# Three of the last quarter's token tiles go through all experts, unsorted

## Chip, cores and metric

One core of a Trainium2 chip runs the whole program. The metric is the device time in microseconds of one execution; a median over several executions is given where there are several. The profile is of one execution.

## What is computed

4 sequences of 1024 tokens, 256 wide, float32. Each goes through a half-weighted mixture-of-experts layer, a recurrent attention-like layer, and the mixture-of-experts layer again:

```python
x = x + 0.5 * ffn(layernorm(x))
x = x + attn(layernorm(x))
x = x + 0.5 * ffn(layernorm(x))
# ffn, for a token h (256 wide): 64 experts of inner width 64, 8 chosen per token
top_vals, top_idx = top_k(softmax(h @ router_w.T), 8)      # comb: 64 weights per token, 56 of them 0
for wgu, wd, w_e in experts:                               # 64 of them
    g, u = split(h @ wgu.T)                                # 128 columns
    acc += (silu(g) * u @ wd.T) * w_e
```

There is also a shared expert, which every token uses. The reference runs every token through all 64 experts and weights 56 of the results by zero.

## The kernel before

**Tiles, quarters and passes.** X holds all 4096 tokens in the on-chip memory as 32 tiles of 128 tokens. The mixture layer is done in four passes n = 0 to 3, each over 16 tiles: passes 0 and 1 are the first layer, passes 2 and 3 the second. "The last quarter" is pass 3. Within a pass:

- *Routing* (`route`, `top_k`, `rank`, `slots`, `table`, `weights`): scores, the 8 chosen experts of each token, and a slot for each of the token's 8 copies, so that copies for one expert lie together in whole blocks of 128. With E = 64 experts and 16 x 8 = 128 blocks of copies at most 192 blocks are needed (BLK), and all 192 are always computed. A table in the on-chip memory says which expert a block belongs to.
- *Scatter*, GpSimd (line 533): 128 indirect DMAs, one for each tile and choice k, write normalised tokens to `z_sorted` in HBM.
- *Expert groups* ("quads", four blocks of 128 rows each, 48 per pass, QUADS). ScalarE's queue loads rows (line 577), TensorE transposes them (line 1070), multiplies by gate and up weights, which lie on chip (line 1085, 128x128 a product), ScalarE does the silu (585), VectorE the product of gate and up (757), TensorE transposes that (1094), VectorE copies it (750), TensorE multiplies by the down weights (1106), which SP loads per group (405), ScalarE and VectorE copy the result out (603, 768), and SP stores it to `e_out` in HBM (413).
- *Gather and combine*: GpSimd reads the 8 results of each token back (line 550; a step is four indirect DMAs, half a tile; 32 steps and 128 DMAs a pass), and VectorE adds each to X with its weight (line 779). `gat` has room for four steps; GpSimd waits for the step four before it to be added (`combined`). In pass 2 and 3 SP stores each finished tile to the output (line 418).

**Order.** Every engine walks through one list of steps, `schedule()`, and does its own part of each step in that order; engines meet only through semaphores. Passes 2 and 3 share one run of 96 groups (`block_steps(2, ...)`). A "tile" step is VectorE's part of one gather step. In the block, the 32 tile steps of pass 2 are put between groups of pass 3, from the sixth group on:

```python
if q >= QUADS + LATE:
    upto = (q - QUADS - LATE + 1) * 2 * HT_TILES // (QUADS - LATE - 2)
    while tiles and len(tiles) > 2 * HT_TILES - upto:
        yield tiles.pop(0)
```

After the block ("end": the last groups are drained) only `tiles[3]`, the tile steps of pass 3, are left. GpSimd has a list of its own: ..., scatter(2), scatter(3), gather(2), gather(3). gather(n) begins with waits for all stores of the pass's groups. TensorE's step for a group is, in order: gate and up of q, transposes of the rows of q + 1, transposes of the hidden values of q - 1, down of q - 2. VectorE's is: product of q, copy of the transposed hidden values of q - 1, copy of half the result of q - 2, and then tile steps if there are any.

## Time and profile before

| what | us |
|---|---|
| median of three runs | 1721.2 (1713.1 to 1727.0) |
| profiled execution | 1716.9 |
| its span, first to last instruction | 1715.0 |
| TensorE busy | 1122.2 (65%) |
| VectorE busy | 896.5 (52%) |
| ScalarE busy | 548.9 (32%) |
| GpSimd busy | 1044.0 (61%) |
| TensorE's clock, mean of what was granted | 0.82 of 2.4 GHz |

All times in the trace count from the start of the span. GpSimd's 1024 gathers and scatters (512 each) are issues of DMAs of 128 rows of 1 KB each; "busy" there is the time of an issue. The 40 slices of the page show the last quarter of the kernel as a stretch with TensorE at 8 to 9 tenths and DMA at 9 tenths (pass 3's groups beside pass 2's gathers), and then four slices with TensorE at 0, DMA at 3 and VectorE at 3 tenths.

### The profile page before, as it was taken

The numbers are of one execution on the slowest core, as the hardware profiler recorded it, in microseconds if no ns is written. First come the engines' busy times: TensorE is split into PE (matmuls) and PEld (weight loads), VectorE is DVE, ScalarE is ACT, GpSimd is POOL, SyncE is SP. The second block draws the span as 40 slices with busy tenths as digits, with TensorE's granted clock in tenths as the row PEclk, the third lists the DMA queues.
The fourth block names the chain that finished last, engine by engine and source line by source line (L and its number), as shares of the span: only waits on it lengthen the run. The fifth ranks groups of instructions, "written<-read, shape, count | busy, mean of one in ns | idle before, by whom it ended". The sixth has DMA issues, their size and how long they took to land.

```text
span 1715.0 us, 27395 instructions
## 1 busy us (share of the span) xinstructions
PE 1122.2 (65%) x7656; PEld 911.9 (53%) x7656; DVE 896.5 (52%) x2467; ACT 548.9 (32%) x1081; POOL 1044.0 (61%) x1041
## 2 busy tenths in 40 slices
PE   4404429989989999846436576598999888870000
PEld 3303318878878777733323444487888777760000
DVE  4665162333336677558688475633333565653333
ACT  3302204444544444330212322244444444430000
POOL 2177777774037755077766777777710776627776
PEclk8656559999999999968668587699999999995555
DMA  9978989999999999534434334699999999973333
GB/s 388 422 288 330 377 295 348 396 390 359 310 315 387 388 344 315 185 121 145 118 116 160 119 139 153 235 379 399 388 330 314 355 394 369 383 298 109 112 113 104
DMA packets 184655, 479.92 MB, mean 280 GB/s; under 512 B 35840, under 2 KB 105920, under 8 KB 168000
## 3 DMA queue, kind: packets, MB, share of 16 engines
q1 hardware_dynamic: 119808, 218.05, 34.8%
q0 software_dynamic: 50880, 159.45, 26.3%
q10 hardware_dynamic: 13824, 100.67, 16.5%
q8 instruction: 71, 1.16, 0.3%
q14 instruction: 72, 0.59, 0.1%
HBM read 247.34 MB, written 230.69 MB: 279 GB/s over the span
## 4 chain that ended last, share of the span: by engine, by line
PE 37%; POOL 28%; issue 21%; DVE 8%; DMA 3%; SPq 1%; ACT 1%; POOLq 0%; DVEq 0%; ACTq 0%
PE bank L1085 16%; POOL z_sorted L533 16%; POOL gat L550 13%; PE bank L1106 8%; PE bank L1070 7%; DVE X L779 2%; PE bank L1094 2%; DMA gat<-e_out,idx 2%; PE bank L1129 1%; PE bank L1179 1%; DVE hT L750 1%; SPq L405 1%; DVE bn L799 1%; DMA rows<-z_sorted 1%; PE bank L1165 0%
## 5 line engine op out<-in xcount | busy, mean ns | idle before, releaser
L550 POOL DMA_INDIRECT gat<-e_out,idx x512 | 524.1, 1024 | 439.5 <-issue 222.4
L533 POOL DMA_INDIRECT z_sorted<-gat,idx x448 | 442.6, 988 | 205.1 <-issue 136.3
L1085 PE MATMUL bank<-wgu,zT 128*128 x3072 | 400.3, 285 | 13.4 <-DVE hid L757 8.2
L1085 PEld LDWEIGHTS bank<-wgu,zT 128*128 128x128 f32 x3072 | 366.3, 195 | 76.0 <-issue 75.7
L779 DVE SCALAR_TENSOR_TENSOR X<-gat,w,X 128x256 f32<-128x256 f32 x512 | 248.4, 485 | 160.2 <-DMA gat<-e_out,idx 146.1
L1106 PE MATMUL bank<-wdn,hT 64*128 64x256 f32 x1536 | 218.2, 401 | 53.3 <-DVE hT L750 27.3
L593 ACT ACTIVATE zT<-bank 128x512 f32<-128x512 f32 x384 | 208.7, 595 | 72.0 <-DMA z_sorted<-gat,idx 60.0
L768 DVE COPY eo<-bank 128x512 f32<-128x512 f32 x192 | 132.7, 691 | 173.4 <-PE bank L1106 172.5
L1070 PE MATMUL bank<-ident,rows 128*128 128x128 f32 x1536 | 202.6, 276 | 20.7 <-DMA rows<-z_sorted 20.7
L757 DVE TENSOR_TENSOR hid<-sg,bank 128x256 f32<-128x256 f32 x192 | 80.4, 419 | 234.6 <-ACT sg L585 229.8
L1070 PEld LDWEIGHTS bank<-ident,rows 128*128 128x128 f32 x1536 | 177.6, 143 | 21.2 <-issue 21.2
L1106 PEld LDWEIGHTS bank<-wdn,hT 64*128 64x128 f32 x1536 | 136.8, 186 | 93.8 <-issue 52.5
L603 ACT ACTIVATE eo<-bank 128x512 f32<-128x512 f32 x192 | 114.6, 597 | 176.8 <-PE bank L1106 176.2
L585 ACT ACTIVATE sg<-bank 128x256 f32<-128x256 f32 x192 | 73.6, 384 | 303.1 <-PE bank L1085 290.8
L750 DVE COPY hT<-bank 128x256 f32<-128x256 f32 x192 | 81.4, 424 | 37.2 <-PE bank L1094 32.0
L1158 PE MATMUL bank<-ident,zr 128*128 128x128 f32 x96 | 22.8, 387 | 116.2 <-ACT zr L608 114.7
L1158 PEld LDWEIGHTS bank<-ident,zr 128*128 128x128 f32 x96 | 16.7, 200 | 122.4 <-ACT zr L608 121.1
L533 POOL DMA_INDIRECT z_sorted<-eo,idx x64 | 67.0, 1047 | 19.5 <-issue 19.5
L1094 PE MATMUL bank<-ident,hid 128*128 128x128 f32 x384 | 73.4, 273 | 0.2
L1129 PE MATMUL bank<-rows,wa 128*128 128x512 f32 x144 | 68.9, 632 | 5.6 <-DVE rows L822 5.6
L1179 PE MATMUL bank<-rw,zT 128*128 128x193 f32 x256 | 69.5, 434 | 0.0
L608 ACT ACTIVATE zr<-X,shift,rstd 128x256 f32<-128x256 f32 x56 | 29.9, 592 | 121.4 <-DVE shift L806 92.1
(161 smaller groups left out, 937.5 us busy)
## 6 DMA issues: line engine op xcount, KB each, us to landing
rows<-z_sorted ACTq DMA_DIRECT2D x96, 1024.0 KB
e_out<-eo SPq DMA_DIRECT2D x192, 512.0 KB
wdn<-in_w_dn_dram SPq DMA_DIRECT2D x768, 64.0 KB
z_sorted<-eo POOLq DMA_DIRECT2D x12, 2048.0 KB, 37.1
z_sorted<-eo SPq DMA_DIRECT2D x12, 2048.0 KB, 24.5
wgu<-in_w_gu_dram SPq DMA_DIRECT2D x8, 1024.0 KB, 18.7
gat<-e_out,idx POOLq DMA_INDIRECT x512
z_sorted<-gat,idx POOLq DMA_INDIRECT x448
```

The lines of the kernel that those rows point to most:

```text
L533: pool.indirect_dma_start(z_sorted[n % 2], bass.IndirectOffsetOnAxis(idx[:, n % 2, j, k:k + 1], 0), scatter_from(n, j, j + 1).rearrange("p ...
L550: pool.indirect_dma_start(gat[:, slot * HALF_K + r, :], None, e_out[n % 2], bass.IndirectOffsetOnAxis(idx[:, n % 2, j, k:k + 1], 0), bound ...
L593: nc.scalar.activation(zT[:, 2 * k:2 * k + 2, :, :].rearrange("p j k t -> p (j k t)"), bank[(ZA, ZB)[k]][:], ACT.Copy).then_inc(free, 1)
L603: nc.scalar.activation(eo[:, g // 2 % 2, b:b + QB - 1:2, :], bank[EA][:].rearrange("p (j c) -> p j c", j=2), ACT.Copy).then_inc(ea_used, 1)
L750: nc.vector.tensor_copy(hT[:, g % 2, :, :].rearrange("p a t -> p (a t)"), bank[HT][:, 0:2 * P]).then_inc(ht_used, 1)
L768: nc.vector.tensor_copy(eo[:, g // 2 % 2, b:b + QB - 1:2, :], bank[EB][:].rearrange("p (j c) -> p j c", j=2)).then_inc(eb_used, 1)
L779: ins = nc.vector.scalar_tensor_tensor(out=X[:, t, :], in0=gat[:, i % 4 * HALF_K + r, :], scalar=w8[:, n % 2, j, k:k + 1], in1=X[:, t, :], ...
L1070: mm = nc.tensor.transpose(bank[(ZA, ZB)[k]][:, (j * KC + kc) * P:(j * KC + kc + 1) * P], rows[:, g // 2 % 2, QB * (g % 2) + 2 * k + j, kc ...
L1085: mm = nc.tensor.matmul(bank[GU][:, j * P:(j + 1) * P], zT[:, j, kc, :], wgu[:, kc * P:][:, bass.ds(e[j], P)], start=(kc == 0), stop=(kc = ...
L1094: mm = nc.tensor.transpose(bank[HT][:, a * P:(a + 1) * P], hid[:, g % 2, 2 * a:2 * a + 2, :].rearrange("p j i -> p (j i)"), ident[:])
L1106: mm = nc.tensor.matmul(bank[(EA, EB)[j % 2]][:, a * D:(a + 1) * D], hT[half, g % 2, a, :], wdn[half, g % 3, a, :], start=True, stop=True)
L1179: mm = nc.tensor.matmul(dst[:, t * D:t * D + RW], zt[:, i % 2, (t * KC + kc) * P:(t * KC + kc + 1) * P], rw[:, kc, :], start=(kc == 0), st ...
```

## The change

`DENSE` = 3 tiles of pass 3 (tiles 13, 14 and 15) take no slots: they are left out of rank, slots, weights, scatter and gather of that pass. The pass's blocks shrink to what 13 tiles can need, 42 groups (`GROUPS[3]`), and the 32 tile steps of pass 2 are spread over 35 groups instead of 41. After "end" the schedule has new steps:

- `every_z`: TensorE transposes the three tiles' normalised tokens, which still lie in `zr` (6 transposes), ScalarE copies them to `zT`.
- 48 steps `every` (plus 3 to drain), s = 3 i + j: experts 4i to 4i+3, tile j. TensorE: two products of 128x512 (four experts' gate and up side by side), two transposes of the hidden values of step s - 2, two products of 128x256 with the down weights for step s - 3, with both halves of the partitions in one product, added up in PSUM over all 16 sets. ScalarE: silu of s, copy of the transposed values of s - 2. VectorE: gate times up, and a second product with the token's weights (zero for experts not chosen). Two PSUM banks and two buffers alternate at each point. SP loads the down weights of four experts, 256 KB, every third step.
- `every_x`: VectorE adds the three sums to X, SP stores the tiles.

The 26 tile steps of pass 3 are spread evenly between the `every` steps from the fifth on, the last two behind the last of them. A new VectorE instruction in `weight_steps(3)` scales the weights of the three tiles. The diff, cut to its core:

```diff
+DENSE = 3
+LAST_TILES = HT_TILES - DENSE
+GROUPS = [QUADS] * (PASSES - 1) + [-(-(LAST_TILES * TOPK + E - 1) // OB) * 2]
+LAST = sum(GROUPS)
+STEPS = E // QB * DENSE
...
-    for q in range(PAIR_Q):
+    for q in range(GROUPS[n] + GROUPS[n + 1]):
         yield "quad", n + q // QUADS, q % QUADS
         if q >= QUADS + LATE:
-            upto = (q - QUADS - LATE + 1) * 2 * HT_TILES // (QUADS - LATE - 2)
+            upto = (q - QUADS - LATE + 1) * 2 * HT_TILES // (GROUPS[n + 1] - LATE - 2)
...
+def tiles_of(n):
+    return LAST_TILES if n == PASSES - 1 else HT_TILES
...
+def dense_steps():
+    yield ("every_z",)
+    for s in range(STEPS + 3):
+        yield "every", s
+    yield ("every_x",)
...
     yield from block_steps(2, tiles[2])
-    yield from tiles[3]
+    every = list(dense_steps())
+    yield from every[:5]
+    yield from spread(every[5:], tiles[3])
...
+            def load_every(i):
+                if i < 3:
+                    sp.wait_ge(eb_full, LAST)
+                else:
+                    sp.wait_ge(ev_down, (i - 2) * DENSE)
+                sp.dma_start(wdn[:, i % 3, :, :],
+                             w_dn[i * QB:(i + 1) * QB].rearrange("(a h) i c -> (h i) a c", h=2)).then_inc(wev_in[i % 3], GOLD)
...
             def scatter(n):
...
-                for j in range(HT_TILES):
+                for j in range(tiles_of(n)):
...
             def gather(n):
...
-                for i in range(2 * HT_TILES):
+                for i in range(2 * tiles_of(n)):
...
+                elif kind == "every":
+                    s = step[1]
+                    if s < STEPS:
+                        act.wait_ge(ev_gu, s + 1)
...
+                        nc.scalar.activation(sg[:, s % 2, :, :],
+                                             bank[(S0, S1)[s % 2]][:].rearrange("p (j o) -> p j o", j=QB)[:, :, 0:I],
+                                             ACT.Silu).then_inc(ev_silu, 1)
+                    if 2 <= s < STEPS + 2:
+                        act.wait_ge(ev_ht, s - 1)
...
+                        nc.scalar.activation(hT[:, s % 2, :, :].rearrange("p a t -> p (a t)"), bank[(GU, HT)[s % 2]][:, 0:2 * P],
+                                             ACT.Copy).then_inc(ev_copied, 1)
...
+            def gate_every(s):
+                i, j = s // DENSE, s % DENSE
+                dve.wait_ge(ev_silu, s + 1)
+                if s >= 2:
+                    dve.wait_ge(ev_ht, s - 1)
+                share = sel[:, LAST_TILES + j, i * QB:(i + 1) * QB].rearrange("p (e o) -> p e o", o=1).to_broadcast([P, QB, I])
+                after(nc.vector.tensor_tensor(hid[:, s % 2, :, :], sg[:, s % 2, :, :],
+                                              bank[(S0, S1)[s % 2]][:].rearrange("p (j o) -> p j o", j=QB)[:, :, I:2 * I],
+                                              ALU.mult))
+                nc.vector.tensor_tensor(hid[:, s % 2, :, :], hid[:, s % 2, :, :], share, ALU.mult).then_inc(ev_hid, 1)
...
+            def every(s):
+                if s < STEPS:
+                    i, j = s // DENSE, s % DENSE
+                    if s == 0:
+                        pe.wait_ge(ev_zb, 1)
+                    if s >= 2:
+                        pe.wait_ge(ev_hid, s - 1)
+                    experts = wgu[:, i * QB * KC * P:(i + 1) * QB * KC * P].rearrange("p (e k o) -> p k e o", e=QB, k=KC)
+                    for kc in range(KC):
+                        mm = nc.tensor.matmul(bank[(S0, S1)[s % 2]][:].rearrange("p (e o) -> p e o", e=QB), zT[:, j, kc, :],
+                                              experts[:, kc, :, :], start=(kc == 0), stop=(kc == KC - 1))
+                    mm.then_inc(ev_gu, 1)
+                if 2 <= s < STEPS + 2:
+                    r = s - 2
+                    pe.wait_ge(ev_hid, r + 1)
+                    if r >= 2:
+                        pe.wait_ge(ev_copied, r - 1)
+                    for a in range(2):
+                        mm = nc.tensor.transpose(bank[(GU, HT)[r % 2]][:, a * P:(a + 1) * P],
+                                                 hid[:, r % 2, 2 * a:2 * a + 2, :].rearrange("p j i -> p (j i)"), ident[:])
+                    mm.then_inc(ev_ht, 1)
+                if s >= 3:
+                    r = s - 3
+                    i, j = r // DENSE, r % DENSE
+                    pe.wait_ge(ev_copied, r + 1)
...
+                    for a in range(2):
+                        mm = nc.tensor.matmul(bank[(ZA, ZB, EA)[j]][:, 0:D], hT[:, r % 2, a, :],
+                                              wdn[:, i % 3, a, :], start=(i == 0 and a == 0),
+                                              stop=(i == E // QB - 1 and a == 1))
+                    mm.then_inc(ev_down, 1)
```

## Rows read from the trace of the kernel before

**Rows 1.** The page: chain of work that ended last, share of the span by engine.

```profile
PE 37%; POOL 28%; issue 21%; DVE 8%; DMA 3%; SPq 1%; ACT 1%; POOLq 0%; DVEq 0%; ACTq 0%
```

**Rows 2.** Busy time by stretch: stretch, length, engines' busy (count), TensorE clock, DMA share, GB/s.

```profile
core 0: us, PE busy (x) PEld busy (x) DVE busy (x) ACT busy (x) POOL busy (x), PEclk, DMA share, GB/s
...
900.00:1000.00 100.00, 63.74 (x191) 39.30 (x192) 65.70 (x198) 28.00 (x61) 73.63 (x71) 0.74 0.42 143
1120.00:1310.00 190.00, 177.70 (x1455) 154.76 (x1455) 65.42 (x128) 88.24 (x171) 99.16 (x102) 1.00 1.00 368
1310.00:1541.00 231.00, 204.00 (x1648) 175.99 (x1644) 132.16 (x276) 99.89 (x193) 130.85 (x128) 0.99 0.98 360
1541.00:1715.00 174.00, 0.00 (x0) 0.00 (x0) 62.30 (x128) 0.00 (x0) 128.91 (x128) 0.50 0.37 109
```

**Rows 3.** Timeline, end of the block: start, length (us), engine, line, operation, idle before.

```profile
1510.32 1.00 POOL L550 DMA_INDIRECT gat<-e_out,idx  x1 [0.30 <-issue]
...
1525.74 2.04 DVE L779 SCALAR_TENSOR_TENSOR X<-gat,w,X 128x256 f32<-128x256 f32 x4
...
1529.12 2.05 PE L1085 MATMUL bank<-wgu,zT 128*128 x16
...
1535.39 1.13 PE L1106 MATMUL bank<-wdn,hT 64*128 64x256 f32 x8 [0.88 <-DVE eo L768]
...
1541.44 1.00 POOL L550 DMA_INDIRECT gat<-e_out,idx  x1 [30.12 <-issue]
```

**Rows 4.** Timeline, the last gathers and the last adds.

```profile
1705.49 1.00 POOL L550 DMA_INDIRECT gat<-e_out,idx  x1 [0.30 <-issue]
1705.84 2.05 DVE L779 SCALAR_TENSOR_TENSOR X<-gat,w,X 128x256 f32<-128x256 f32 x4 [3.61 <-DMA gat<-e_out,idx]
1706.79 0.99 POOL L550 DMA_INDIRECT gat<-e_out,idx  x1 [0.30 <-issue]
1708.09 1.00 POOL L550 DMA_INDIRECT gat<-e_out,idx  x1 [0.30 <-issue]
1710.85 2.04 DVE L779 SCALAR_TENSOR_TENSOR X<-gat,w,X 128x256 f32<-128x256 f32 x4 [2.97 <-DMA gat<-e_out,idx]
```

**Rows 5.** Timeline, pass 3's first groups and the first gathers of pass 2.

```profile
1310.49 2.05 PE L1085 MATMUL bank<-wgu,zT 128*128 x16
1314.63 2.05 PE L1085 MATMUL bank<-wgu,zT 128*128 x16
...
1332.79 1.04 POOL L550 DMA_INDIRECT gat<-e_out,idx  x1 [82.81 <-DMA e_out<-eo]
...
1336.77 1.00 POOL L550 DMA_INDIRECT gat<-e_out,idx  x1 [0.31 <-issue]
...
1343.31 2.04 DVE L779 SCALAR_TENSOR_TENSOR X<-gat,w,X 128x256 f32<-128x256 f32 x4 [2.73 <-DMA gat<-e_out,idx]
```

**Rows 6.** Waits from 1310 to 1545 us: engine, line, releaser, total, times, longest.

```profile
POOL gat L550 <- DVE X L779: 10.9, 7, 3.6
```

**Rows 7.** TensorE's timeline where the block runs beside attention products, clock 1.00.

```profile
629.69 1.98 PE L1129 MATMUL bank<-lm,wa 128*128 128x512 f32 x4
631.51 1.95 PE L1085 MATMUL bank<-wgu,zT 128*128 x16
...
706.37 1.99 PE L1148 MATMUL bank<-wa,ks 128*128 128x256 f32 x8
708.20 1.95 PE L1085 MATMUL bank<-wgu,zT 128*128 x16
...
710.86 0.38 PE L1094 MATMUL bank<-ident,hid 128*128 128x128 f32 x2
711.17 1.14 PE L1106 MATMUL bank<-wdn,hT 64*128 64x256 f32 x8
```

**Rows 8.** Timeline, groups of pass 2 beside the last scatters of pass 3.

```profile
1218.78 2.05 PE L1085 MATMUL bank<-wgu,zT 128*128 x16
...
1249.01 0.97 POOL L533 DMA_INDIRECT z_sorted<-gat,idx  x1 [0.30 <-issue]
...
1255.55 2.05 PE L1085 MATMUL bank<-wgu,zT 128*128 x16
```

**Rows 9.** The page: costly groups; busy, mean ns of one, idle before and its releaser.

```profile
L757 DVE TENSOR_TENSOR hid<-sg,bank 128x256 f32<-128x256 f32 x192 | 80.4, 419 | 234.6 <-ACT sg L585 229.8
L585 ACT ACTIVATE sg<-bank 128x256 f32<-128x256 f32 x192 | 73.6, 384 | 303.1 <-PE bank L1085 290.8
```

More of the change, by code:

```diff
@@ L153, in schedule @@
         yield from weight_steps(n)
-    tiles = [[("tile", n, j, c) for j in range(HT_TILES) for c in range(2)] for n in range(PASSES)]
+    tiles = [[("tile", n, j, c) for j in range(tiles_of(n)) for c in range(2)] for n in range(PASSES)]
     yield from block_steps(0, tiles[0], beside_steps(0))
@@ L343, in build @@
             sem("decay_a"), sem("decay_d"), sem("scale_a"), sem("scale_d"), sem("scale_out"))
+        wev_in = [sem(f"wev_in{i}") for i in range(3)]
+        ev_zt, ev_gu, ev_silu, ev_hid, ev_ht, ev_copied, ev_down, ev_x = (
+            sem("ev_zt"), sem("ev_gu"), sem("ev_silu"), sem("ev_hid"), sem("ev_ht"), sem("ev_copied"), sem("ev_down"), sem("ev_x"))
+        ev_zb = sem("ev_zb")
         dve_link = sem("dve_link")
@@ L509, in _ @@
                 elif kind == "end":
-                    store_quad((step[1] + 2) * QUADS - 2)
-                    store_quad((step[1] + 2) * QUADS - 1)
+                    g = first_group(step[1] + 2)
+                    store_quad(g - 2)
+                    store_quad(g - 1)
+                    if step[1] == 2:
+                        for i in range(3):
+                            load_every(i)
                 elif kind == "tile":
@@ L515, in _ @@
                         store_out(j - 1, n)
-                    if n >= 2 and j == HT_TILES - 1 and c:
+                    if n >= 2 and j == tiles_of(n) - 1 and c:
                         store_out(j, n)
+                elif kind == "every":
+                    i = step[1] // DENSE + 3
+                    if step[1] % DENSE == 0 and i < E // QB:
+                        load_every(i)
+                elif kind == "every_x":
+                    sp.wait_ge(ev_x, 1)
+                    for j in range(LAST_TILES, HT_TILES):
+                        t = HT_TILES + j
+                        sp.dma_start(out[t // TILES, (t % TILES) * P:(t % TILES + 1) * P, :], X[:, t, :]).then_inc(stored, GOLD)
             sp.wait_ge(stored, B * TILES * GOLD)
@@ L544, in gather @@
                         for r in range(HALF_K):
[L545 removed]
+                            j_own = slot * HALF_K + r
+                            pool.wait_ge(scattered[j_own], TOPK * GOLD * (scatters - (scatters == PASSES and j_own >= LAST_TILES)))
                     if n * 2 * HT_TILES + i >= 4:
@@ L572, in load_rows @@
                 if o == 0:
-                    for j in range(HT_TILES):
+                    for j in range(tiles_of(n)):
                         act.wait_ge(scattered[j], TOPK * GOLD * (n + 1))
@@ L927, in slots @@
             def slots(n, h):
-                own = slice(h * TILES, (h + 1) * TILES)
-                base = nbase[:, h:h + 1, :].to_broadcast([P, TILES, E])
+                own = own_tiles(n, h)
+                count = own.stop - own.start
+                keys = slice(0, count * TOPK)
+                base = nbase[:, h:h + 1, :].to_broadcast([P, count, E])
                 if h == 0:
@@ L964, in weights @@
             def weights(n, h, s):
-                own = slice(h * TILES, (h + 1) * TILES)
+                own = own_tiles(n, h)
+                count = own.stop - own.start
+                keys = slice(0, count * TOPK)
                 bits = sel[:, own, :].bitcast(I32)
@@ L977, in weights @@
                     linked(nc.vector.tensor_tensor(sel[:, own, :], bits, mask[:, own, :], ALU.add))
-                    for t in range(TILES):
+                    for t in range(count):
                         linked(nc.vector.max(key8[:, h * TILES + t, :], key[:, h * TILES + t, :]))
                     settle()
-                    for t in range(TILES):
+                    for t in range(count):
                         linked(nc.vector.max(low8[:, t, :], sel[:, h * TILES + t, :]))
@@ L1059, in _ @@
                     evict_e(g)
+                elif kind == "every_w":
+                    tiles = slice(LAST_TILES, HT_TILES)
+                    after(nc.vector.scalar_tensor_tensor(out=sel[:, tiles, :], in0=sel[:, tiles, :], scalar=0.5,
+                                                         in1=rtot[:, tiles].rearrange("p (t o) -> p t o", o=1).to_broadcast(
+                                                             [P, DENSE, E]),
+                                                         op0=ALU.mult, op1=ALU.mult))
+                elif kind == "every":
+                    if step[1] < STEPS:
+                        gate_every(step[1])
+                elif kind == "every_x":
+                    add_every()
         @block_ctx.tensor
@@ L1243, in _ @@
                     down(g)
+                elif kind == "every_z":
+                    pe.wait_ge(z_done[0], pair_no(PASSES - 1, 1, PAIRS - 1) + 1)
+                    pe.wait_ge(za_used, LAST)
+                    pe.wait_ge(zb_used, LAST)
+                    for j in range(DENSE):
+                        t = TILES - DENSE + j
+                        for kc in range(KC):
+                            mm = nc.tensor.transpose(bank[(ZA, ZB)[j // 2]][:, (j % 2 * KC + kc) * P:(j % 2 * KC + kc + 1) * P],
+                                                     zr[:, t // 2 % 2, t % 2, kc * P:(kc + 1) * P], ident[:])
+                    mm.then_inc(ev_zt, 1)
+                    consumed(pe, ("wo", B - 1, 0))
+                    consumed(pe, ("wo", B - 1, 1))
+                    pe.wait_ge(hid_done, LAST)
+                    pe.wait_ge(ht_used, LAST)
+                elif kind == "every":
+                    every(step[1])
                 elif kind == "drain":
```

103 lines of the change are left out of this document (70 added, 33 removed).

## Prediction

> **What bounds the kernel now.** I read the page's chain of work first, then the busy times by stretch, then the timeline around two handovers: where the last quarter's expert block ends and where the last gathers end. The chain goes by TensorE through the expert blocks and by GpSimd through scatters and gathers [rows 1]. By stretch [rows 2], from 1310 to 1541 us TensorE is busy 204 of 231 us at clock 0.99; from 1541 to the end TensorE has nothing and GpSimd issues 128 indirect gathers, 128.9 us busy in 174. So the last tenth of the kernel is one serial list of gathers: one starts every 1.30 us, VectorE adds four of them in 2.04 us and then waits again [rows 4].
>
> The handover [rows 3]: the last tile step of pass 2 (gathers of the pass before the block's) starts on VectorE at 1525.7, TensorE's last down product ends at 1535.39 + 1.13 = 1536.5, and the first gather of the last quarter starts at 1541.4, after the store of the last expert group has landed. GpSimd itself had been free since 1511.3.
>
> **What the change takes away and what waits on it.** Three of 16 tiles leave the sorted path.
>
> 1. *Scatters of the last quarter, 128 to 104.* They run beside the groups of pass 2 and end at about 1250 [rows 8]; nothing waits for them then (the last quarter's rows are needed only near 1300). Directly they are worth nothing. What they cost is DMA contention: eight groups from 1218.8 to 1255.6 took 36.8 us, where the free pace is 4.14 us each, 33.1 us [rows 5, 8]. 24 fewer scatters end some 31 us earlier, which gives back most of that difference of 3.7 us. I take 3 us (bounds 0 and 4). Those three microseconds are on TensorE's path, so everything behind comes 3 us earlier.
>
> 2. *Expert groups of the last quarter, 48 to 42.* At the mean pace of this block, 218.6 us for 47 groups = 4.65 us [rows 3, 5], six are worth 28 us. But the block is tied to the gathers of pass 2, whose 32 tile steps stand in VectorE's order between the groups: before, one every 41/32 = 1.28 groups (5.3 us at the free pace), after, one every 35/32 = 1.09 groups (4.5 us). GpSimd makes one such step's data in 4 x 1.31 = 5.24 us. So before the block was the slower (GpSimd waited 10.9 us on VectorE [rows 6]), and after, the gathers are: VectorE will wait on gathered data at most tile steps. The end of the block is then counted from the gathers: they start at 1332.8 - 3 = 1329.8 [rows 5], need what they needed less the waits, 1511.3 - 1332.8 - 10.9 = 167.6 us, so are issued by 1497.4. From a step's fourth gather to VectorE it is 2.8 us at the end of the kernel and 6.5 us in the loaded block [rows 4, 5]; the last tile step starts at 1499 to 1503, and I add up to 3 us for groups that DMA delays. I take 1502.5, where it was 1525.7. What follows it up to TensorE's last product has the same order as before, 10.8 us: 1513.3. So of the 28 us, 20 come, and 3 more by item 1.
>
> 3. *The three tiles through all experts.* 6 transposes, at half of the 0.31 us that two take with their handover [rows 7] some 0.8 us with the drain, and three ScalarE copies (a 128x256 activation costs 0.38 [rows 9]) and their handovers: 2.2 us, in which TensorE is idle for about 1.5. First dense product at 1515.5.
> Then 48 steps (16 sets of four experts by three tiles). One step on TensorE, by starts of following groups [rows 7]: two products of 128x512 (four instructions) 631.51 - 629.69 = 1.82; two transposes 711.17 - 710.86 = 0.31; two products of 128x256 (four instructions), half of 708.20 - 706.37 = 1.83 for eight, 0.92. Together 3.05; 3.1 with a little for the waits of three groups. Lower bound 3.0; upper bound, if each of the three groups paid a further 0.33 us of idle time as the block does once per group, 4.0.
> 47 starts x 3.1 = 145.7: last dense product starts at 1661.2.
> Does something else in the loop last longer than 3.1? VectorE: two products of 0.42 with a wait between them, about 0.95 a step, plus 2.05 for a tile step every 1.8 steps: 2.1 of 3.1 us. ScalarE: 0.38 and 0.4. The round trip product - activation - two VectorE products is 0.2 + 0.4 + 0.95 = 1.6 us behind the product, 3.6 with a tile step before it; TensorE has 4.3 us of other work before it needs the result (two buffers). It fits, by 0.7 us.
> Expert weights: 256 KB per three steps on SP's queue, issued two to seven steps ahead of use; with DMA at 0.37 share in this stretch [rows 2] they are hidden. SP's stores of finished tiles are behind those waits, and late by a few steps only.
>
> 4. *Gathers, 128 to 104.* They start 4.9 us after the block, at 1518.2, and need 104 x 1.31 = 136.2: 1654.4, plus 2.8 and the adds. Dense step s allows a tile step every 1.81 x 3.1 = 5.6 us, slower than 5.24, and gather buffers are four steps deep, so GpSimd is held back late in the stretch by VectorE, which costs nothing: TensorE's list is the longer.
>
> 5. *The end.* From 1661.2: product 2.0, activation 0.43, two VectorE products 0.9: 1664.5. VectorE's order then has the last two tile steps, 4.1, and three adds from PSUM at 0.45: 1670.0. (The last transposes, copy and down products take 1.9 of that beside it.) From the last add to the end it was 1715.0 - 1712.9 = 2.1 us [rows 4]; three stores behind it instead of one, 0.7 more. Span: 1672.8, call it 1673, against 1715.0: 42 us less.
>
> VectorE's added product with both inputs in SBUF could slow the gathers. In [rows 4] VectorE's adds have two SBUF inputs as well and the gathers beside them keep 1.00 us busy and 1.30 between starts. The Trainium skill (SBUF — State Buffer, Who interferes with whom) says that such a VectorE instruction contends with a GpSimd instruction that reads SBUF. By that rule at its worst 48 x 0.42 = 20 us would be put on GpSimd's list and the span would be about 1683 instead of 1673; the trace does not agree.
>
> **Rivals.**
> *The gathers stay the last to end.* If the dense step is at its lower bound and the block ends at its early bound, the list of gathers (1654.4 + 2.8 + 2.05 for the last tile step, then adds and stores 4.2) ends at 1663.5. For: GpSimd's pace is very regular. Against: 48 steps would have to fit in 140 us, with nothing for waits. Time 1663.5.
> *Step gaps.* Each group of the dense step pays its own 0.33 us, step 4.0: 47 x 0.9 = 42 us more, 1715, no change. Against: the starts in [rows 7] include such gaps already.
> *VectorE's tile steps lie open.* If the 0.7 us of slack is not there, and the wait for gathered data falls into the loop, each of 26 tile steps adds its 2.05 us to TensorE's list: 53 us, 1726. It decides once a gate result comes over 4.3 us after its product. For: VectorE works in order and waits at tile steps. Against: by item 3 and 4 the data are there 9 us before.
> *The clock, the case on the other side.* TensorE's granted clock is 0.50, its level of 1.2 GHz, whenever it has nothing [rows 2], and 0.74 in a stretch in which it is busy 64 of 100 us. If the dense loop ran at 1.2 GHz throughout, its step would be about 6.0: 47 x 2.9 = 136 us more, 1809. Its place is the pause between block and loop and any waits inside the loop. Against: at 94% busy the clock is 1.00, at 88% with stalls 0.99 [rows 2], the pause is only some 2 us, and a loop that is bound by TensorE has no idle time; a slow loop would be still busier. The Trainium skill (TensorE: Matmul & The Clock Gate, Part 4) adds that transposes do not count as activity for the clock; they are only a tenth of a step, and in the block, where they are over a quarter of the time, the clock holds.
>
> **How the numbers follow.** Dense products on TensorE end last, 1673: 0.70. Gathers last, 1663: 0.08. VectorE's port slows GpSimd, 1683: 0.03. Step gaps, 1715: 0.08. Tile steps open, 1726: 0.06. Clock, 1809: 0.05. The profiled execution has a span of 1715.0 in 1716.9 us; the median of the three runs is 1721.2 (1713.1 to 1727.0), so I take the difference off the median: 1721.2 - 42 = 1679. The likeliest case's own range is a dense step of 3.0 to 3.4 (-5, +14), a block end 4 us either way and the runs' scatter of 6: 1665 to 1700. The range for 8 in 10 reaches to the gathers-last case and to a step of 3.5: 1663 to 1706. Faster by over 1% (about what a measurement can tell here; below 1704): the first three cases and a part of the step gaps, 0.83. Within 1%: 0.09. Slower: 0.08.
>
> **What would show it.** TensorE's last product of the block near 1513 (was 1536.5); VectorE waiting on gathers at many tile steps between 1340 and 1500, GpSimd not waiting on VectorE there; dense 128x512 products every 3.1 us at clock 1.00; GpSimd idle on VectorE in the last third; chain of the last 155 us by TensorE, not GpSimd. Wrong if dense starts lie over 3.5 us apart, if VectorE's gate waits lie behind tile steps, or if the granted clock in the last 155 us is not near 1.

## The result and the profile after

| | before | after |
|---|---|---|
| median, us | 1721.2 (1713.1 to 1727.0) | 1674.2 (1668.9 to 1676.8) |
| ratio, 95% interval | | 0.972 [0.968, 0.975] |
| span of the profiled execution | 1715.0 | 1672.4 |
| first group of pass 3 starts | 1310.5 | 1312.4 |
| last group of pass 3 starts | 1529.1 | 1512.7 |
| first gather of the last quarter starts | 1541.4 | 1525.4 |
| last gather's issue ends | 1709.1 | 1664.4 |

A repetition gave 1674.7 against 1725.95, ratio 0.970 [0.967, 0.973]. The span is 42.6 us shorter; 42 was forecast. By the table, the last block starts 1.95 us later; from its first to its last group it is 218.6 - 200.3 = 18.35 us shorter; from there to the first gather is 0.3 longer; the list of last gathers is 167.65 - 139.06 = 28.6 shorter (128 against 104 gathers); from its end to the end of the span it is 8.0 instead of 5.9 us, 2.1 longer: 1.95 - 18.35 + 0.3 - 28.6 + 2.1 = -42.6.

The page of the kernel after: chain of work by engine; the slices of granted clock, of DMA's busy share and of GB/s.

```profile
PE 41%; POOL 24%; issue 13%; DVE 11%; DMA 9%; ACT 2%; SPq 0%; POOLq 0%; DVEq 0%; ACTq 0%
PEclk8756658999999999977665877689999999999999
DMA  9978989999999999744442443489999999995444
```

The last four slices, where TensorE had nothing and its clock was at its lower level [rows 2], are at 9, which is 90% or more. GpSimd has lost only 4 points of the chain [rows 1], and the chain of the last stretch alone (1515 us to the end) says why: it still goes by the gathers, not by TensorE.

```profile
by line: POOL gat L609 60.1%; issue 19.1%; DMA gat<-e_out,idx 7.2%; DVE X L883 3.8%; DMA e_out<-eo 2.3%; PE bank L1225 2.2%; DVE eo L853 1.3%; POOLq L243 0.8%; DVE X L871 0.4%; DVEq L243 0.2%; POOLq L606 0.1%; POOLq L604 0.1%; SPq L448 0.0%
```

By stretch (length, engines' busy time with counts, clock, DMA share, GB/s): pass 3's block from its first to its last group, and the dense loop. They answer to the last two of [rows 2].

```profile
1312.44:1512.71 200.27, 175.75 (x1396) 152.81 (x1395) 118.82 (x251) 84.71 (x164) 132.11 (x128) 0.97 1.00 360
1530.00:1660.00 130.00, 126.89 (x456) 76.27 (x455) 81.82 (x186) 29.77 (x91) 100.43 (x98) 1.00 0.47 137
```

The timeline from the end of the block into the dense loop, which answers to [rows 3]: start, length, engine, line, operation, idle time before and what ended it.

```profile
1501.05 2.04 DVE L883 SCALAR_TENSOR_TENSOR X<-gat,w,X 128x256 f32<-128x256 f32 x4
1503.74 1.00 POOL L609 DMA_INDIRECT gat<-e_out,idx  x1 [0.30 <-issue]
1505.19 2.04 DVE L883 SCALAR_TENSOR_TENSOR X<-gat,w,X 128x256 f32<-128x256 f32 x4
1509.32 2.04 DVE L883 SCALAR_TENSOR_TENSOR X<-gat,w,X 128x256 f32<-128x256 f32 x4
1518.97 1.14 PE L1225 MATMUL bank<-wdn,hT 64*128 64x256 f32 x8 [0.88 <-DVE eo L853]
1520.04 0.87 PE L1406 MATMUL bank<-ident,zr 128*128 128x128 f32 x6
1522.03 5.39 PE L1239 MATMUL bank<-wgu,zT 128*128 128x512 f32 x12 [1.12 <-ACT zT L793]
1525.36 0.99 POOL L609 DMA_INDIRECT gat<-e_out,idx  x1 [20.62 <-DMA e_out<-eo]
...
1530.28 1.88 PE L1239 MATMUL bank<-wgu,zT 128*128 128x512 f32 x4
1531.99 0.38 PE L1248 MATMUL bank<-ident,hid 128*128 128x128 f32 x2
1532.21 1.03 PE L1260 MATMUL bank<-wdn,hT 128*128 128x256 f32 x4
```

The same view of the end, which answers to [rows 4].

```profile
1654.89 1.88 PE L1239 MATMUL bank<-wgu,zT 128*128 128x512 f32 x4
1659.01 1.89 PE L1260 MATMUL bank<-wdn,hT 128*128 128x256 f32 x8
1661.09 2.05 DVE L883 SCALAR_TENSOR_TENSOR X<-gat,w,X 128x256 f32<-128x256 f32 x4 [2.40 <-DMA gat<-e_out,idx]
1663.42 1.00 POOL L609 DMA_INDIRECT gat<-e_out,idx  x1 [0.30 <-issue]
1666.28 2.05 DVE L883 SCALAR_TENSOR_TENSOR X<-gat,w,X 128x256 f32<-128x256 f32 x4 [3.14 <-DMA gat<-e_out,idx]
1668.24 1.07 DVE L871 TENSOR_TENSOR X<-X,bank 128x256 f32<-128x256 f32 x3
1669.34 1.30 SPq L575 DMA_DIRECT2D out_dram<-X  x3
```

TensorE's last product ends at 1660.9. GpSimd issues its last gather 2.5 us after that, its rows are there at 1666.3, and the three adds from PSUM wait in VectorE's order behind the last tile step. So the list that ends last is the gathers', by these rows. Whether the dense list is hidden under it or also holds it back is not to be read here; that is the first question of the experiments. The second is what sets the length of the block.

### The profile page after: what moved, and what is told of

It is laid out like the page before. It is cut to its first block, busy times and chain, and to the rows that moved or that the text cites. A ratio compares the mean times of both kernels' runs of the same rounds, so it can differ in the third digit from the quotient of the medians.

```text
span 1672.4 us, 28023 instructions
## 1 busy us (share of the span) xinstructions
PE 1236.8 (74%) x7925; PEld 976.2 (58%) x7932; DVE 911.8 (55%) x2516; ACT 569.1 (34%) x1156; POOL 1002.2 (60%) x993
## 4 chain that ended last, share of the span: by engine, by line
PE 41%; POOL 24%; issue 13%; DVE 11%; DMA 9%; ACT 2%; SPq 0%; POOLq 0%; DVEq 0%; ACTq 0%
PE bank L1204 18%; POOL gat L609 16%; PE bank L1225 9%; POOL z_sorted L591 8%; PE bank L1189 8%; DMA z_rows<-zr 3%; DVE X L883 2%; PE bank L1213 2%; DMA gat<-e_out,idx 2%; PE bank L1283 1%; DMA gat<-z_rows 1%; PE bank L1333 1%; DVE bn L903 1%; PE bank L1319 1%; DMA scales<-rows 1%
## 5 line engine op out<-in xcount | busy, mean ns | idle before, releaser
L609 POOL DMA_INDIRECT gat<-e_out,idx x488 | 507.1, 1039 | 445.6 <-issue 270.8
L591 POOL DMA_INDIRECT z_sorted<-gat,idx x424 | 418.3, 987 | 196.2 <-issue 128.7
L1204 PE MATMUL bank<-wgu,zT 128*128 x2976 | 394.8, 288 | 23.2 <-DVE hid L842 17.1
L1204 PEld LDWEIGHTS bank<-wgu,zT 128*128 128x128 f32 x2976 | 361.5, 198 | 83.9 <-issue 83.5
L883 DVE SCALAR_TENSOR_TENSOR X<-gat,w,X 128x256 f32<-128x256 f32 x488 | 237.0, 486 | 105.5 <-DMA gat<-e_out,idx 92.0
L1225 PE MATMUL bank<-wdn,hT 64*128 64x256 f32 x1488 | 211.0, 401 | 45.8 <-issue 26.0
L652 ACT ACTIVATE zT<-bank 128x512 f32<-128x512 f32 x372 | 202.2, 595 | 72.0 <-PE bank L1189 62.5
L1189 PE MATMUL bank<-ident,rows 128*128 128x128 f32 x1488 | 197.1, 276 | 23.1 <-DMA rows<-z_sorted 23.1
L1225 PEld LDWEIGHTS bank<-wdn,hT 64*128 64x128 f32 x1488 | 131.6, 186 | 85.4 <-issue 59.5
L1239 PE MATMUL bank<-wgu,zT 128*128 128x512 f32 x192 | 90.4, 595 | 4.2 <-DVE hid L865 3.1
L591 POOL DMA_INDIRECT z_sorted<-eo,idx x64 | 66.5, 1040 | 19.5 <-issue 19.5
```

Source lines behind the costliest of these rows:

```text
L591: pool.indirect_dma_start(z_sorted[n % 2], bass.IndirectOffsetOnAxis(idx[:, n % 2, j, k:k + 1], 0), scatter_from(n, j, j + 1).rearrange("p ...
L609: pool.indirect_dma_start(gat[:, slot * HALF_K + r, :], None, e_out[n % 2], bass.IndirectOffsetOnAxis(idx[:, n % 2, j, k:k + 1], 0), bound ...
L652: nc.scalar.activation(zT[:, 2 * k:2 * k + 2, :, :].rearrange("p j k t -> p (j k t)"), bank[(ZA, ZB)[k]][:], ACT.Copy).then_inc(free, 1)
L883: ins = nc.vector.scalar_tensor_tensor(out=X[:, t, :], in0=gat[:, i % 4 * HALF_K + r, :], scalar=w8[:, n % 2, j, k:k + 1], in1=X[:, t, :], ...
L1189: mm = nc.tensor.transpose(bank[(ZA, ZB)[k]][:, (j * KC + kc) * P:(j * KC + kc + 1) * P], rows[:, g // 2 % 2, QB * (g % 2) + 2 * k + j, kc ...
L1204: mm = nc.tensor.matmul(bank[GU][:, j * P:(j + 1) * P], zT[:, j, kc, :], wgu[:, kc * P:][:, bass.ds(e[j], P)], start=(kc == 0), stop=(kc = ...
```

## Experiments

The theory after the traces, called G: the gathers' list ends last, the dense list is hidden, and 3 tiles are near the point where the two balance. Its rival, called T: dense work on TensorE is the bound, as predicted, or it slows the gathers, by VectorE's port or by VectorE's order. For the length of the block there are two more: B, its tile steps wait for gathered data and hold up the groups; D, the DMA engines are full and its bytes set its length. For each kernel, its expectation comes first and the measurement after it.

**Dense steps left out.**

```diff
-    every = list(dense_steps())
-    yield from every[:5]
-    yield from spread(every[5:], tiles[3])
+    yield from tiles[3]
+    yield ("every_x",)
...
-    nc.vector.tensor_tensor(X.., X.., bank[(ZA, ZB, EA)[j]][:, 0:D], ALU.add)
+    nc.vector.tensor_scalar(X.., X.., 1.0, None, ALU.mult)
```

> The changed kernel without the 48 dense steps and without their weight loads; the three tiles keep the shared expert's part only, so their output lacks the 64 experts (VectorE multiplies them by 1 where the sums were added). Gathers last (G): the last quarter's gathers still start near 1525 us and are 104 x 1.31 = 136 us instead of 139; span about 1668, 3 to 5 us under the changed kernel's 1672. TensorE last (T, as predicted): taking its list away lets the end fall to the gathers' own end, 8 us or more: 1664 or less.

Measured 1672.0, ratio 0.970 [0.966, 0.974], span 1672.1: nothing is gained by leaving 48 dense steps out. Its gathers by form in this stretch (busy, mean ns of one), its first and last gather, and its last tile step:

```profile
L605 POOL DMA_INDIRECT gat<-e_out,idx x104 | 104.2, 1002 | 51.3 <-issue 31.4 <-DMA e_out<-eo 19.9
1528.87 1.00 POOL L605 DMA_INDIRECT gat<-e_out,idx  x1 [19.89 <-DMA e_out<-eo]
1663.50 1.00 POOL L605 DMA_INDIRECT gat<-e_out,idx  x1 [0.30 <-issue]
1666.30 2.04 DVE L877 SCALAR_TENSOR_TENSOR X<-gat,w,X 128x256 f32<-128x256 f32 x4 [3.01 <-DMA gat<-e_out,idx]
```

The list takes 1664.5 - 1528.9 = 135.6 us here and 139.1 beside the dense loop. That 3.5 us is all that the dense loop costs the gathers; in the total it is lost in how the executions differ ahead of it (this block started at 1315.4, the other at 1312.4).

**Last gathers left out.**

```diff
-    yield from spread(every[5:], tiles[3])
+    yield from every[5:]
...
-            gather(3)
```

The 13 sorted tiles are stored at the end of the block instead.

> The changed kernel without the 104 gathers of the last quarter and without the 26 tile steps on VectorE; the 13 sorted tiles lack their experts' part and are stored when the block ends. What is left is TensorE's dense list alone. G: 47 starts at 2.80 us from about 1522, end of products near 1659, span 1662 to 1663, some 10 us less than with gathers. T: the dense list is the bound, so the time stays at 1672 within 2 us.

Measured 1663.4, ratio 0.965 [0.961, 0.970], span 1660.4. Last products, the adds that wait on them, and the stores:

```profile
1654.28 1.89 PE L1264 MATMUL bank<-wdn,hT 128*128 128x256 f32 x8
1656.21 1.08 DVE L875 TENSOR_TENSOR X<-X,bank 128x256 f32<-128x256 f32 x3 [2.82 <-PE bank L1264]
1657.32 1.32 SPq L580 DMA_DIRECT2D out_dram<-X  x3
```

The dense list alone ends 12 us ahead of both lists together. With the kernel before it this bounds both: gathers alone 1672.1, dense alone 1660.4, both 1672.4 (spans). G holds.

**One tile more and one less.**

```diff
-DENSE = 3
+DENSE = 4
...
+                        pe.wait_ge(eb_used, LAST)
...
-    bank[(ZA, ZB, EA)[j]][:, 0:D]
+    bank[(ZA, ZB, EA, EB)[j]][:, 0:D]
```

> Four dense tiles instead of three: 40 expert groups, 96 gathers, 64 dense steps. With a dense step of 2.80 us: from 1522 the last dense product starts at 1522 + 63 x 2.80 = 1698, span about 1707, 35 us slower than three tiles and now bound by TensorE, while GpSimd's list ends near 1655. If the step is bound by the gathers' pace and not by TensorE, the time goes the other way, to 1662.

Measured 1708.3, ratio 0.992 [0.989, 0.996], span 1705.6. The last products and adds, and GpSimd's wait for a free buffer (total, times, longest):

```profile
1698.69 1.89 PE L1261 MATMUL bank<-wdn,hT 128*128 128x256 f32 x8
1700.62 1.41 DVE L871 TENSOR_TENSOR X<-X,bank 128x256 f32<-128x256 f32 x4 [0.86 <-PE bank L1261]
POOL gat L609 <- DVE X L883: 35.4, 16, 3.5
```

Now TensorE ends last and GpSimd waits 35.4 us: 64 steps from about 1521 to 1698.7 do not fit under 96 gathers. The block's 40 groups took 199.8 us, no less than 42 had. With `DENSE = 2`:

> Two dense tiles: 112 gathers in the last list (8 more, 10.6 us), 44 groups (2 more), 32 dense steps. Gathers last and groups at 4.9 us each: 10.6 + 9.8 = 20 us slower than three tiles, 1694. If the block's end is set by the pass 2 gathers and not by the number of groups: 10.6 us slower, 1685. If TensorE's list had been the later one with three tiles: faster than three tiles or equal.

Measured 1688.2, ratio 0.979 [0.974, 0.983], span 1686.6, 14 us over three tiles:

```profile
L609 POOL DMA_INDIRECT gat<-e_out,idx x112 | 114.5, 1022 | 58.2 <-issue 57.6 <-DVE X L883 0.6
1681.23 2.05 DVE L883 SCALAR_TENSOR_TENSOR X<-gat,w,X 128x256 f32<-128x256 f32 x4 [3.12 <-DMA gat<-e_out,idx]
```

The list of 112 gathers took 148.3 us, 9.3 more than that of 104, and the block of 44 groups 4.7 more than that of 42. The two groups were expected to be worth 9.8; why they are worth half of it is taken up below. So on both sides of three the time is up, by 14 and by 34 us, for the two reasons that G gives.

**The second VectorE product left out.**

```diff
-                after(nc.vector.tensor_tensor(hid.., sg.., bank.., ALU.mult))
-                nc.vector.tensor_tensor(hid.., hid.., share, ALU.mult).then_inc(ev_hid, 1)
+                nc.vector.tensor_tensor(hid.., sg.., bank.., ALU.mult).then_inc(ev_hid, 1)
```

> The changed kernel without VectorE's second product of each dense step (the weights of the three tiles' experts are left out, so their output is wrong by that). By the rule that a VectorE instruction with two inputs in the on-chip memory holds up GpSimd, the mean gather in the last stretch falls from 1.035 us back to the 1.007 of the kernel before, and the time by about 3 us. If the longer issues have another cause (the weight loads, TensorE's traffic), the mean stays at 1.03 and the time within 1 us.

Measured 1671.0, ratio 0.968 [0.965, 0.972], span 1669.8. Its gathers, and those of the kernel after:

```profile
L609 POOL DMA_INDIRECT gat<-e_out,idx x104 | 105.7, 1016 | 49.8 <-issue 30.8 <-DMA e_out<-eo 18.4 <-DVE X L882 0.6
```

```profile
L609 POOL DMA_INDIRECT gat<-e_out,idx x104 | 107.7, 1035 | 52.0 <-issue 30.8 <-DMA e_out<-eo 20.6 <-DVE X L883 0.6
```

With the second product, whose two inputs lie in SBUF, a gather's issue is 1035 instead of 1016 ns long, 104 x 0.019 = 2.0 us in all. It is one trace without it; the seven other kernels with three or four dense tiles and both products have 1033 to 1049, so the difference lies outside their spread; with two dense tiles it is 1022. The span, 1669.8 for 1672.4, can't tell 2 us: the blocks before it differ as much. What the rest of the dense loop adds (1002 to 1016) was not taken apart.

**Groups and gathers apart.** The last pass keeps its 48 groups, with 104 gathers.

```diff
-GROUPS = [QUADS] * (PASSES - 1) + [-(-(LAST_TILES * TOPK + E - 1) // OB) * 2]
+GROUPS = [QUADS] * PASSES
```

> The changed kernel with 48 instead of 42 expert groups in the last quarter (six more blocks of rows that nobody reads, tile steps again one per 1.28 groups). The groups' share of the gain alone is given back: block 218 us between first and last group start as in the kernel before, last gathers start 16 to 18 us later, span 1688 to 1691. If the block's end were set by the gathers of pass 2 alone, six more groups would cost under 10 us: 1682 or less.

Measured 1700.35, ratio 0.984 [0.979, 0.988], span 1698.7, some 10 us over what was expected. The six groups fewer are thus worth 1700.35 - 1674.67 = 25.7 us, and the 24 gathers fewer, with the dense steps for them, 1725.95 - 1700.35 = 25.6. In the trace the block took 219.8 us, 19.5 over 42 groups in the kernel after; of the 26.3 us between the two spans another 5.9 are in a block that started later (1318.3), which nothing in the edit explains. So the groups are worth some 20 us of block, and the 25.7 holds some of that scatter.

**The block bare.** All gathers of the last two passes and their tile steps are left out; the block has its 42 groups and nothing beside them; all tiles but the dense ones are stored behind it.

```diff
-    yield from block_steps(2, tiles[2])
+    yield from block_steps(2, [])
-    yield from spread(every[5:], tiles[3])
+    yield from every[5:]
...
-            gather(2)
-            gather(3)
```

> The changed kernel without the gathers of passes 2 and 3 and without their tile steps; the output of the second layer lacks the sorted experts. The last block then runs beside nothing. If the traffic of the gathers is what delays its groups: 41 x 4.14 = 170 us from first to last group start instead of 200, TensorE's last product of the block near 1490, dense list alone after it, span about 1630. If groups are delayed by their own traffic (rows, results, down weights): 185 us or more and a span over 1645.

Measured 1631.6, ratio 0.946 [0.941, 0.950], span 1631.8. The block, first to last group:

```profile
1309.53:1483.53 174.00, 170.29 (x1396) 147.90 (x1394) 62.98 (x123) 84.78 (x164) 0.00 (x0) 1.00 0.91 305
```

174.0 us, 4.24 a group, instead of 200.3. DMA's share falls from 1.00 to 0.91 and TensorE is busy 98% of it. So gathers and tile steps cost the block 26 us. The kernel leaves out both at once, so it can't say how much of that is traffic and how much VectorE's order.

**Tile steps of pass 2 later and thinner.** If waits on gathered data held the groups, fewer tile steps, and later, should free them. First variant: the first one after group 10, then one per 1.2 groups, 27 in the block; the last five go among the dense steps.

```diff
+            if n == 2:
+                upto = max(0, (q - QUADS - 8) * 5 // 6)
...
-    yield from tiles
+    if n != 2:
+        yield from tiles
...
-    yield from every[:5]
-    yield from spread(every[5:], tiles[3])
+    yield from every[:3]
+    yield from spread(every[3:], tiles[2] + tiles[3])
```

> The changed kernel with the tile steps of pass 2 put later and thinner into the block: first after group 10 instead of 6, one every 1.2 groups, 27 of 32 in the block, the other 5 spread with the 26 of pass 3 between the dense steps. Block tied to its gathers (theory B): VectorE no longer waits for gathered data in the block, the block ends 15 to 20 us earlier (TensorE's last down product near 1503), GpSimd's pause of 20.6 us between the two gather lists falls to under 6 us, span 1650 to 1658. Block bound by DMA traffic (rival D): the same bytes have to move, block end stays near 1520, span 1668 to 1675.

Measured 1685.4, ratio 0.977 [0.971, 0.982], span 1683.6: some 30 us over the forecast, and slower than the kernel after. GpSimd's waits:

```profile
1372.22 1.00 POOL L612 DMA_INDIRECT gat<-e_out,idx  x1 [13.52 <-DVE X L886]
1529.64 1.00 POOL L612 DMA_INDIRECT gat<-e_out,idx  x1 [5.69 <-DVE X L886]
POOL gat L612 <- DVE X L886: 22.6, 7, 13.5
```

VectorE no longer waits on data, but the gather buffers are full before its first tile step. GpSimd stands 22.6 us up to 1520 and 5.7 more at 1529.6, and what it loses falls behind the block, into the list that ends last: its first gather is issued at 1535.3, 24.8 us after the last group's start, where the kernel after needs 12.7. The block itself took 195.0 us with no wait of VectorE on gathered data in it.

**Thinner but not later.** The same edit with `LATE` (as in the kernel after) in the place of 8: 30 tile steps in the block, two among the dense steps.

> The changed kernel with the tile steps of pass 2 one every 1.2 groups instead of 1.09, from the same group on: 30 of 32 in the block, two between the first dense steps. If VectorE's waits for gathered data lengthen the block and the later placing before failed only because it held GpSimd back (its first wait there was 13.5 us), then: VectorE's waits in the block fall from 32 to under 10 us, GpSimd waits for VectorE under 3 us, the block (first to last group start) takes 195 to 197 us instead of 200, and the span falls by 3 to 5 us, to about 1668. If DMA traffic alone sets the block's length: no difference, within 2 us.

> The kernel with one tile step per 1.2 groups once more: 1665 to 1672, 4 to 8 us below the changed kernel.

> The kernel with one tile step per 1.2 groups, and VectorE's three last adds and their stores put before the last tile step instead of behind it. The dense sums are there about 5 us before the last gathered data, so the adds (1.07 us) and two of the four last stores fall into VectorE's last wait: 1.5 to 2.5 us less than the same kernel without it, 1666. If the end is set by something else than VectorE's last instructions, no difference.

The third of these was to bring the adds forward ahead of the last tile step:

```diff
+    last = spread(every[3:-1], tiles[2] + tiles[3])
+    yield from last[:-1]
+    yield every[-1]
+    yield last[-1]
```

It did not: the step that became the last has nothing on VectorE, and its tile step at 1653.84 still stood ahead of the adds at 1655.80. It is one more sample of the second variant, not a trial of that idea.

| kernel | median | ratio, interval | block, us |
|---|---|---|---|
| after | 1674.2 | 0.972 [0.968, 0.975] | 200.3 |
| after, repeated | 1674.7 | 0.970 [0.967, 0.973] | 200.8 |
| thinner | 1668.2 | 0.966 [0.963, 0.969] | 191.4 |
| thinner, repeated | 1673.2 | 0.969 [0.966, 0.972] | 198.1 |
| thinner, third | 1668.5 | 0.968 [0.966, 0.971] | 189.8 |

VectorE does not wait on gathered data in any of the three, and the block is 2 to 11 us shorter. That is what B expected (195 to 197 us, and 3 to 5 us off the span) and not what D did (no difference), but equal orders are 8 us apart here, and the second missed its forecast of 1665 to 1672. Some 0.3% for the thinner order, with overlapping intervals; it points to a gain and does not settle it. GpSimd's waits on VectorE in the first of them, and its first gather of the last quarter:

```profile
POOL gat L612 <- DVE X L886: 6.3, 8, 1.6
1527.50 1.00 POOL L612 DMA_INDIRECT gat<-e_out,idx  x1 [8.74 <-DMA e_out<-eo]
```

Held 6.3 us, and 11.9 in the repetition, GpSimd starts its last list 14 us after the last group's start; held 28.3 us in the late kernel, 25 us after it. (This profiled execution had a slower pass 2 than the others: its block began at 1322.0.)

## Where the block's time is, from all traces together

First to last group of pass 3, by stretch in each trace; MB is GB/s times length.

| kernel | groups | tile steps in it | us | us a group | VectorE's waits on gathered data | MB | GB/s | DMA share |
|---|---|---|---|---|---|---|---|---|
| before | 48 | 32 | 218.6 | 4.65 | 9.6 | 79.8 | 365 | 1.00 |
| 48 groups kept | 48 | 32 | 219.8 | 4.68 | 7.9 | 80.0 | 364 | 0.99 |
| `DENSE = 2` | 44 | 32 | 204.9 | 4.77 | 21.7 | 75.0 | 366 | 1.00 |
| after | 42 | 32 | 200.3 | 4.88 | 32.3 | 72.1 | 360 | 1.00 |
| after, repeated | 42 | 32 | 200.8 | 4.90 | 46.9 | 72.5 | 361 | 1.00 |
| dense left out | 42 | 32 | 201.6 | 4.92 | 30.8 | 72.0 | 357 | 1.00 |
| last gathers left out | 42 | 32 | 200.8 | 4.90 | 40.3 | 72.3 | 360 | 1.00 |
| one product | 42 | 32 | 198.3 | 4.84 | 45.2 | 72.0 | 363 | 1.01 |
| thinner | 42 | 30 | 191.4 | 4.67 | 0 | 70.8 | 370 | 1.02 |
| thinner, repeated | 42 | 30 | 198.1 | 4.83 | 0 | 70.7 | 357 | 1.00 |
| thinner, third | 42 | 30 | 189.8 | 4.63 | 0 | 70.8 | 373 | 1.02 |
| late | 42 | 27 | 195.0 | 4.76 | 0 | 69.6 | 357 | 1.00 |
| `DENSE = 4` | 40 | 32 | 199.8 | 5.12 | 58.3 | 69.7 | 349 | 1.00 |
| bare | 42 | 0 | 174.0 | 4.24 | 0 | 53.1 | 305 | 0.91 |

The bytes add up: 41 groups bare are 53.1 MB, 1.30 each; 128 gathers of 128 rows of 1 KB are 16.8 MB and the stores of 16 finished tiles 2.1: 72.0, which is what the kernel after moved. Two limits lie close together in this block, and the traces show something of each.

*The groups' own pace.* Where VectorE waits little or not at all for gathered data, a group takes 4.63 to 4.83 us, with 48 groups as with 42, against 4.24 bare; the DMA engines are busy throughout, and bare they are not. That the bytes set this pace is the likeliest reading: in the late and thinner kernels TensorE waits 9 to 15 us at its down products for something that the profile does not name, in the bare one 0.7. It is not shown, as the rate itself goes from 349 to 373 GB/s at a share of 1.00 to 1.02, and so predicts no length: 69.7 MB at 360 GB/s would be 194 us for the 40 groups, which took 199.8.

*The list of pass 2's gathers.* From the first issue to the end of the last it is 170.5 to 172.8 us in every kernel with 32 tile steps and 40 to 44 groups. The fewer groups there are, the longer VectorE waits on gathered data, and between 42 and 40 groups the block gets no shorter. TensorE's wait behind it grows alike, at the gate and up products (total, times, longest):

```profile
DVE X L883 <- DMA gat<-e_out,idx: 32.3, 18, 4.5
POOL gat L609 <- DVE X L883: 0.3, 1, 0.3
PE bank L1204 <- DVE hid L842: 14.1, 10, 2.3
```

```profile
DVE X L883 <- DMA gat<-e_out,idx: 58.3, 29, 3.9
PE bank L1204 <- DVE hid L842: 27.4, 21, 3.0
```

The first is the kernel after, the second the one with `DENSE = 4`. So six groups less, at 4.65 us worth 28, brought 18.4: at the groups' own pace 42 would take 41 x 4.65 = 191, and by this reading the gathers' list holds them at 200. The thinner kernels, which take those waits away, lie at 190, 191 and 198. Two things stay open: why the rate goes from 349 to 373 GB/s (the thinner order has nearly both ends, 357 and 373), and why executions with 32 and 47 us of VectorE's waits have blocks of the same length.

## Why the prediction was right, and where its steps were not

The time (1674 for 1679, span 1672.4 for 1673) was right. The mechanism it was hung on, TensorE's dense list as the last to end (chance 0.70), was not; the case that came is the rival in which the gathers stay last (0.08), with the block ending later than that rival supposed.

- *Scatters, item 1* (3 us from pass 2). Not seen: pass 2 from its first to its 49th group took 213.9 us before and, in eleven profiled executions of kernels with 104 scatters, 210.7 to 218.8, mean 213.6. Scatters did end at 1220.7 instead of 1250, and the 20 groups from 1228.9 on ran at 4.14, but for one at 4.90. But before that the trace of after has two places (from 1129.3 and from 1181.2) where two groups together took 13.0 and 12.2 us instead of 8.3; before, no group of this pass but its first took over 5.7. The rows of the first place, products of the gate and up weights, of which one took 3.62 us instead of 2.05:

```profile
1129.30 2.05 PE L1204 MATMUL bank<-wgu,zT 128*128 x16
...
1136.56 3.62 PE L1204 MATMUL bank<-wgu,zT 128*128 x16
...
1142.27 2.05 PE L1204 MATMUL bank<-wgu,zT 128*128 x16
```

  The contention that I priced from one place of [rows 8] moves about from execution to execution and is of the same size as the gain. The first gather of pass 2 started at 1333.9, not 1329.8: this term was 4.1 us off.
- *Groups, item 2* (block's last product starts at 1512.2, ends at 1513.3). It ended at 1520.1, 6.8 later, and its own way of counting, from the gathers, says where. The gathers started 4.1 late, which is the term above. Their 128 issues took 170.8 us from first to last where 167.6 was taken, 3.2 more. From the start of the last issue to the last tile step it was 5.6 us for 6.1, and from there to the last product's end the 10.8 us that were forecast: 4.1 + 3.2 - 0.5 = 6.8. The forecast that VectorE would wait on data (32.3 us in 18 places) and GpSimd would not wait on VectorE (0.3 us, against 10.9 before [rows 6]) came true. In this one trace the last four tile steps, from 1495.1 on, found their data there; in the repetition and with `DENSE = 4` all of the late ones waited for it, and with one product left out too:

```profile
1507.99 2.05 DVE L883 SCALAR_TENSOR_TENSOR X<-gat,w,X 128x256 f32<-128x256 f32 x4 [1.36 <-DMA gat<-e_out,idx]
1513.33 2.05 DVE L883 SCALAR_TENSOR_TENSOR X<-gat,w,X 128x256 f32<-128x256 f32 x4 [2.02 <-DMA gat<-e_out,idx]
```

  These two are from the repetition. So counting the block's end from the gathers was right to 3 us. What the working never looked at is how near the other limit is: [rows 2] has the DMA share of this block at 0.98 with 360 GB/s, and with traffic beside them the groups took 190 to 198 us in the thinner kernels, where nothing of VectorE's waits held them.
- *Dense step, item 3* (3.1 us). 2.80: two products of 128x512 1531.99 - 1530.28 = 1.71 for 1.82, transposes 0.22 for 0.31, down products 0.87 for 0.92. Each term was taken from one run of products in [rows 7], as if its length were proportional to their number, and 0.05 was added for waits that there hardly were: TensorE waited on gates four times, 3.1 us in all. The trace of before has a run of eight instructions of 128x512 next to the run of four:

```profile
622.12 3.70 PE L1129 MATMUL bank<-lm,wa 128*128 128x512 f32 x8
625.66 1.95 PE L1085 MATMUL bank<-wgu,zT 128*128 x16
```

  Eight take 625.66 - 622.12 = 3.54 us and four 1.82, so four more cost 1.72, which is what the dense step paid; 0.10 of the 1.82 comes once a run there. In the dense loop the kinds of product change as often and no such 0.1 is to be seen. The runs in [rows 7] stand beside down products on half the partitions (64*128), which the loop has not; whether that is the reason was not tested. From first to last dense product it was 1654.9 - 1522.0 = 132.9 us instead of 145.7, 13 us less. This is the largest error of the sum, and it turned the order of the two lists. It was stated as bounded below by 3.0, which was too high for the same reason.
- *The rivals inside the loop.* Clock: 1.00 through the loop, at its level of 2.4 GHz, after a pause of 1.1 us. Step gaps: no, steps are 2.80 apart. Tile steps open: no, gates came late four times.
- *VectorE's port.* In [rows 4] nothing of it was to be seen, and the forecast left it out. The Trainium skill (SBUF — State Buffer, Who interferes with whom) has a VectorE instruction with two SBUF inputs contend with a GpSimd instruction that reads SBUF. The runs agree in sign, in one trace without the product: 2.0 us for it instead of the 20 of the worst case, and 3.5 for the whole loop; tile steps, which have two SBUF inputs as well, left the gathers at 1002 ns in the kernel without dense steps.
- *Gather list, item 4* (136.2 us from 1518.2 to 1654.4). 139.1 from 1525.4 to 1664.4. "GpSimd is held back late in the stretch by VectorE" did not come (0.6 us), as a tile step comes every 1.81 x 2.80 = 5.1 us instead of 5.6.
- *The end, item 5* (span 1673 from the last dense product at 1661.2). The order on VectorE was right: last tile step, then three adds, then three stores. It started from the last gather (1666.3) instead of the last gate. The rival's 1663.5 misses by 9 us: 7 for the start of the gathers, 3 for their pace, and 1 less behind the last of them (8.0 us for 9.05).

So the time came out by luck, as the errors cancel: -13 in the dense list took it out of the way, and +7 in the block with +3 in the gathers put the other list, which was forecast to end first, where the sum had the dense list. The kernels without one or the other list show this; the total could not have.

## What to carry over

When two lists end nearly together, price both with the same care: the last of them sets the time, and some 0.1 us too much in each of 144 pieces is enough to name the wrong one. A piece's price is better read from the difference of a long and a short run of it than from one run. Where two lists are woven into each other, as groups and gathers are in the block, taking work from one is worth its mean pace only until the other holds it: six groups at 4.65 us brought 18.4 and not 28, and the next two nothing. And where a serial list (gathers here) is what ends last, no order is worth having that makes its engine wait for buffers, even for work far ahead of the end.

## What had not been expected of the hardware

- Kernels that are the same up to that point differ by up to 8 us over pass 2's 48 groups (210.7 to 218.8, in eleven traces), by stalls of a few us at places that change; a gain of 3 us there can't be read from one trace.
- The DMA engines, at a busy share of 0.99 to 1.02, moved 349 to 373 GB/s in stretches of the same kind.
- An issue of an indirect gather took 1.002 us beside VectorE's tile steps alone, 1.016 with a dense loop with one VectorE product (one trace each), 1.033 to 1.049 with two.
- Eight instructions of 128x512 on TensorE took 3.54 us and four 1.82 beside expert groups, clock 1.00: 0.43 each and 0.10 once a run. In the dense loop four took 1.71.
